# A four-layer graph stack: the start's load order, the last product in high and low parts, and (1 + eps) placed on adj's diagonal

**Profile.** The page is one execution under the profiler, slowest core; times in us unless marked ns, Lnnn a source line. Parts: engine busy times, 40 slices in busy tenths (PEclk is TensorE's granted clock), DMA queues, the critical chain, the costliest instruction groups (busy, mean ns, idle before and its releaser), DMA issues.

```text
span 4941.3 us, 108330 instructions
## 1 busy us (share of the span) xinstructions
PE 4754.5 (96%) x43520; PEld 3911.3 (79%) x43520; DVE 3248.0 (66%) x6560; ACT 2719.6 (55%) x5634; POOL 2386.0 (48%) x2138
## 2 busy tenths in 40 slices
PE   7999999999999999999999999999999999999998
PEld 5778787787878878788787778887788877887777
DVE  6749567494774947749486584865839568495673
ACT  5729356293662936628275382754828447183571
POOL 6437274372743727436183461825528255282641
PEclk9999999999999999999999999999999999999999
DMA  5132041320413204132031321303113041220410
GB/s 162 47 90 83 9 137 44 92 80 9 142 40 94 79 11 140 40 99 80 25 125 35 106 75 43 112 27 118 63 49 111 22 118 63 69 96 17 122 50 9
DMA packets 202276, 362.77 MB, mean 73 GB/s; under 512 B 26672, under 2 KB 127792, under 8 KB 201776
## 3 DMA queue, kind: packets, MB, share of 16 engines
q1 hardware_dynamic: 201776, 355.84, 23.2%
HBM read 104.08 MB, written 16.78 MB: 24 GB/s over the span
## 4 chain that ended last, share of the span: by engine, by line
PE 88%; DVE 5%; ACT 4%; POOL 2%; issue 1%; SPq 1%; DMA 0%; DVEq 0%; POOLq 0%
PE psum L1088 20%; PE psum L1065 11%; PE psum L1045 9%; PE psum L985 9%; PE psum L984 9%; PE psum L983 9%; PE psum L1129 5%; PE psum L1218 4%; PE psum L1003 4%; PE psum L1144 2%; PE psum L991 2%; PE psum L1158 2%; POOL rstd L464 1%; ACT xn L647 1%; ACT adjT_hi L605 1%; PE psum L1195 1%
## 5 line engine op out<-in xcount | busy, mean ns | idle before, releaser
L794 DVE CUSTOM_DVE_ANT_0 row<-psum,row,we_neg 128x1024 f32<-128x1024 f32 x1024 | 1303.3, 1274 | 35.8 <-DMA row<-adj_sided 22.2
L613 ACT ACTIVATE row<-row,neg_max 128x1024 f32<-128x1024 f32 x1024 | 1173.2, 1146 | 79.9 <-DVE neg_max L794 77.7
L1088 PE MATMUL psum<-ident,row 128*128 128x128 f32 x8192 | 1117.0, 281 | 10.0 <-ACT row L613 9.4
L1088 PEld LDWEIGHTS psum<-ident,row 128*128 128x128 f32 x8192 | 940.7, 144 | 193.4 <-issue 116.3
L514 POOL COPY row<-adj_sided 128x1024 f32 x768 | 786.4, 1045 | 232.6 <-PE psum L1088 225.6
L458 POOL TENSOR_SCALAR var_e<-mv 128x4 f32<-128x4 f32 x128 | 26.5, 207 | 1695.1 <-DVE mv L831 1695.1
L1045 PE MATMUL psum<-ks,qs 96*128 96x512 f32 x2048 | 740.6, 444 | 41.7 <-DVE neg_max L794 33.3
L804 DVE COPY pT<-psum 128x512 f32<-128x512 f32 x1024 | 703.0, 686 | 108.1 <-PE psum L1088 108.0
L623 ACT ACTIVATE pT<-psum 128x512 f32<-128x512 f32 x1024 | 598.8, 585 | 108.0 <-PE psum L1088 107.1
L983 PE MATMUL psum<-z_lo,adjT_hi 128*128 128x256 f32 x2048 | 600.1, 293 | 0.0
L985 PE MATMUL psum<-z_hi,adjT_lo 128*128 128x256 f32 x2048 | 579.7, 283 | 0.0
(11 more groups left out here) (128 smaller groups left out, 7352.7 us busy)
## 6 DMA issues: line engine op xcount, KB each, us to landing
row<-adj_sided SPq DMA_DIRECT2D x256, 512.0 KB, 3.0
adj_n<-in_adj_dram SPq DMA_DIRECT2D x64, 1024.0 KB, 7.1
x<-in_x_dram SPq DMA_DIRECT2D x32, 1024.0 KB, 6.1
ks<-k_hi SPq DMA_DIRECT2D x256, 128.0 KB, 2.6
qs<-q_hi SPq DMA_DIRECT2D x512, 64.0 KB, 2.5
ks<-k_lo SPq DMA_DIRECT2D x128, 128.0 KB, 2.6
qs<-q_lo SPq DMA_DIRECT2D x256, 64.0 KB, 2.0
out_dram<-y_out SPq DMA_DIRECT2D x32, 512.0 KB, 3.0
```

The lines of the kernel that those rows point to most:

```text
L613: nc.scalar.activation(row[:, u % ROW_SLOTS, :], row[:, u % ROW_SLOTS, :], ACT.Exp, scale=-1.0, bias=neg_max[:, u:u + 1], accum_out=row_su ...
L794: nc.vector.tensor_tensor_reduce(row[:, n % ROW_SLOTS, :], score_pair(n), row[:, n % ROW_SLOTS, :], we_neg[:, n % H:n % H + 1], 3e38, ALU. ...
L1088: last = nc.tensor.transpose(pT_bank(k)[:, i * P:(i + 1) * P], row[:, u % ROW_SLOTS, j * P:(j + 1) * P], ident)
```

**Old kernel.**

| | before |
|---|---|
| median of 3 runs | 4937.2 us (4931.84 to 4944.47) |
| profiled execution | 4943.11 us, span 4941.3 us |
| TensorE matmul busy | 4754.5 us, 96% of the span |
| VectorE / ScalarE / GpSimd busy | 66% / 55% / 48% |
| chain that ended last | PE 88%, DVE 5%, ACT 4%, POOL 2% |
| mean granted TensorE clock | 0.982 |

**Computes.**

```python
# layer 0: attention, 8 heads; scores = q k^T / sqrt(32) + adj * W_e, masked where adj is 0
x = _layernorm(x + attention(x, adj, adj, W_q, W_k, W_v, W_e, W_o))
# layer 1: softplus(xn @ W_self + (I - normalised adj) @ xn @ W_neigh)
x = _layernorm(x + spectral(x, adj, gamma, beta, W_self, W_neigh))
# layer 2: x + relu(adj @ h @ W_rel + b_rel + h @ W_root),  h = layer norm of x
x = _layernorm(x + conv(x, adj, W_rel, b_rel, W_root, ln_gamma, ln_beta))
# layer 3
aggregated = jnp.einsum('bnm,bmd->bnd', adj, x)
h = (1.0 + eps) * x + aggregated
h = jax.nn.relu(h @ W1 + b1)
x = _layernorm(x + (h @ W2 + b2))
```

**Patch.** There are three parts. At the start, the loads of adj tiles 1 to 3 of the first graph and the second stack of q are issued after the row copies of tile 0 instead of before them. In the last product, u and W2 are kept as high and low float32r parts and multiplied by three matmuls; ScalarE writes all eight high parts, ScalarE and VectorE write the full u, and VectorE the low parts. In layer 3, (1 + eps) is added to the diagonal blocks of adj transposed: GpSimd adds up the block and diag_eps, ScalarE writes the high part once layer 2's product is done, VectorE the low part, and the float32 matmuls with diag_eps are gone.

```diff
@@ SyncE: batch and start
+                    if b == 0 and t == 0:
+                        load_adj(0, 0, 1)
+                        stack_q(0, 0, 1)
+                        for i in range(2, NP):
+                            load_adj(0, 0, i)
...
             stack_q(0, 0, 0)
-            for i in range(1, NP):
-                load_adj(0, 0, i)
-            stack_q(0, 0, 1)
@@ GpSimd, after x2d
+                for half in range(NH):
+                    if half == 0:
+                        pool.wait_ge(adjT_lo_done.sem, adjT_lo_done.at(b, NT * NH))
+                    nc.gpsimd.tensor_tensor(diag_full[:, half, :, :], diagonal(adjT_hi[v].bitcast(F32), half),
+                                            diagonal(adjT_lo.bitcast(F32), half), ALU.add).then_inc(diag_sum.sem, 1)
+                    pool.wait_ge(diag_sum.sem, diag_sum.at(b, half + 1))
+                    nc.gpsimd.tensor_tensor(diag_full[:, half, :, :], diag_full[:, half, :, :],
+                                            diag_eps[:, :].unsqueeze(1).to_broadcast([P, TPH, P]), ALU.add)\
+                        .then_inc(diag_eps_sum.sem, 1)
@@ ScalarE, after project(b + 1, 0, q_hi)
                 act.wait_ge(conv_ps.sem, conv_ps.at(b, NP))
+                for half in range(NH):
+                    act.wait_ge(diag_eps_sum.sem, diag_eps_sum.at(b, half + 1))
+                    nc.scalar.activation(diagonal(adjT_hi[v], half), diag_full[:, half, :, :], ACT.Copy)\
+                        .then_inc(diag_hi.sem, 1)
...
-                for k in range(0, KT * NH, 2):
+                for k in range(KT * NH):
                     act.wait_ge(u_ps.sem, u_ps.at(b, k + 1))
-                    nc.scalar.activation(uT[:, k % KT, ...], bank[4 + k % 4][:, :], ACT.Relu, ...)
+                    nc.scalar.activation(uT_hi[:, k % KT, cols], bank[4 + k % 4][:, :], ACT.Relu,
+                                         bias=b1[:, k % KT:k % KT + 1]).then_inc(u_hi.sem, 1)
+                    if k % 2 == 0:
+                        nc.scalar.activation(u_raw[:, k % KT, cols], bank[4 + k % 4][:, :], ACT.Relu,
+                                             bias=b1[:, k % KT:k % KT + 1]).then_inc(u_act.sem, 1)
@@ VectorE, after the norm of layer 2, ahead of project(b + 1, 0, q_hi, q_lo)
+                for half in range(NH):
+                    dve.wait_ge(diag_hi.sem, diag_hi.at(b, half + 1))
+                    nc.vector.tensor_tensor(diagonal(adjT_lo, half), diag_full[:, half, :, :],
+                                            diagonal(adjT_hi[v].bitcast(F32), half), ALU.subtract)\
+                        .then_inc(diag_lo.sem, 1)
...
+                def u_low(k):
+                    dve.wait_ge((u_act, u_dve)[k % 2].sem, (u_act, u_dve)[k % 2].at(b, k // 2 + 1))
+                    dve.wait_ge(u_hi.sem, u_hi.at(b, k + 1))
+                    cols = slice((k // KT) * HALF, (k // KT + 1) * HALF)
+                    nc.vector.tensor_tensor(uT_lo[:, k % KT, cols], u_raw[:, k % KT, cols],
+                                            uT_hi[:, k % KT, cols].bitcast(F32), ALU.subtract).then_inc(u_lo.sem, 1)
+
+                for k in range(0, KT * NH, 2):
+                    u_low(k)
+                    dve.wait_ge(u_hi.sem, u_hi.at(b, k + 2))
+                    nc.vector.tensor_scalar(u_raw[:, (k + 1) % KT, ...], bank[4 + (k + 1) % 4], ..., ALU.add,
+                                            ALU.max).then_inc(u_dve.sem, 1)
+                    u_low(k + 1)
@@ TensorE
+                pe.wait_ge(diag_lo.sem, diag_lo.at(b, NH))
                 for k in range(CT * NH):
...
                     for j in range(NT):
-                        split_product(..., j == 0, False)
-                    for i in range(TPH):
-                        last = nc.tensor.matmul(bank[k][:, i * P:(i + 1) * P], cur[:, half * TPH + i, feats], diag_eps,
-                                                start=False, stop=i == TPH - 1)
+                        last = split_product(..., j == 0, j == NT - 1)
...
                         for c in range(KT):
-                            last = nc.tensor.matmul(bank[i][:, (t % 2) * D:(t % 2 + 1) * D],
-                                                    uT[:, c, t * P:(t + 1) * P], w2[:, c, :],
-                                                    start=c == 0, stop=c == KT - 1)
+                            last = split_product(bank[i][:, (t % 2) * D:(t % 2 + 1) * D],
+                                                 uT_hi[:, c, t * P:(t + 1) * P], uT_lo[:, c, t * P:(t + 1) * P],
+                                                 w2_hi[:, c, :], w2_lo[:, c, :], c == 0, c == KT - 1)
```

More of the change, by code:

```diff
@@ L92, in gnn_stack_kernel @@
         w1_lo = sb("w1_lo", [P, CT, HID], F32R)
-        w2 = sb("w2", [P, KT, D])
+        w2_hi = sb("w2_hi", [P, KT, D], F32R)
+        w2_lo = sb("w2_lo", [P, KT, D], F32R)
         brel_bc = sb("brel_bc", [P, D])
@@ L171, in gnn_stack_kernel @@
         w1_raw = at("w1_raw", m, [P, CT, HID], F32)
+        w2_raw = at("w2_raw", m + 4 * KB, [P, KT, D], F32)
         we_ge, we_sign, we_abs, we_floor, we_safe, we_inv, we_below = [at(f"we_step{i}", m + 8 * KB + 64 * i, [P, H], F32)
@@ L174, in gnn_stack_kernel @@
         eps_bc = at("eps_bc", m + 9 * KB, [P, 1], F32)
+        diag_full = at("diag_full", m + 64 * KB, [P, NH, TPH, P], F32)
         y_out = [at("y_out0", m + 64 * KB, [P, TPH, D], F32), at("y_out1", m + 60 * KB, [P, TPH, D], F32)]
@@ L181, in gnn_stack_kernel @@
         x2d = at("x2d", m + 56 * KB, [P, NT, D], F32)
-        uT = at("uT", m + 48 * KB, [P, KT, N], F32)
+        uT_hi = at("uT_hi", m + 48 * KB, [P, KT, N], F32R)
+        u_raw = at("u_raw", m + 32 * KB, [P, KT, N], F32)
+        uT_lo = at("uT_lo", m + 32 * KB, [P, KT, N], F32R)
         FIRST_K = (4, 6, 5, 7)
@@ L235, in gnn_stack_kernel @@
         consts = sem("consts")
-        w1_hi_done = sem("w1_hi_done")
-        w1_lo_done = sem("w1_lo_done")
+        w12_hi_done = sem("w12_hi_done")
+        w12_lo_done = sem("w12_lo_done")
         ident_zero = sem("ident_zero")
@@ L304, in gnn_stack_kernel @@
         b2_added = tally("b2_added", NT)
+        diag_sum = tally("diag_sum", NH)
+        diag_eps_sum = tally("diag_eps_sum", NH)
+        diag_hi = tally("diag_hi", NH)
+        diag_lo = tally("diag_lo", NH)
         h_ps = tally("h_ps", 4)
@@ L308, in gnn_stack_kernel, with diagonal @@
         u_ps = tally("u_ps", KT * NH)
+        u_hi = tally("u_hi", KT * NH)
         u_act = tally("u_act", KT * NH // 2)
         u_dve = tally("u_dve", KT * NH // 2)
+        u_lo = tally("u_lo", KT * NH)
         y3_ps = tally("y3_ps", NP)
         y_done = tally("y_done", NT)
+        def diagonal(t, half):
+            w = t.ap[0][0]
+            return bass.AP(t.tensor, t.offset + half * (NT * HALF + TPH * HALF), [[w, P], [HALF + P, TPH], [1, P]])
         def rows(t, pair):
@@ L335, in load_weights @@
                 n = 0
-                for dst, src in ((wo, W_oT), (w_rel, L2_W_rel), (w_root, L2_W_root), (w1_raw, L3_W1), (w2, L3_W2)):
+                for dst, src in ((wo, W_oT), (w_rel, L2_W_rel), (w_root, L2_W_root), (w1_raw, L3_W1), (w2_raw, L3_W2)):
                     sp.dma_start(dst, src.rearrange("(t p) n -> p t n", p=P)).then_inc(weights_in, 16)
@@ L701, in batch @@
                         .then_inc(h_hi.sem, 1)
-                for k in range(0, KT * NH, 2):
+                for k in range(KT * NH):
                     act.wait_ge(u_ps.sem, u_ps.at(b, k + 1))
-                    nc.scalar.activation(uT[:, k % KT, (k // KT) * HALF:(k // KT + 1) * HALF], bank[4 + k % 4][:, :],
-                                         ACT.Relu, bias=b1[:, k % KT:k % KT + 1]).then_inc(u_act.sem, 1)
+                    cols = slice((k // KT) * HALF, (k // KT + 1) * HALF)
[4 more added lines that the diff above has]
+                                             bias=b1[:, k % KT:k % KT + 1]).then_inc(u_act.sem, 1)
                 if has_next:
@@ L718, in _ @@
             act.wait_ge(weights_in, 16 * WEIGHT_DMAS)
-            nc.scalar.activation(w1_hi, w1_raw, ACT.Copy).then_inc(w1_hi_done, 1)
+            nc.scalar.activation(w1_hi, w1_raw, ACT.Copy).then_inc(w12_hi_done, 1)
+            nc.scalar.activation(w2_hi, w2_raw, ACT.Copy).then_inc(w12_hi_done, 1)
             act.wait_ge(k_stacked.sem, k_stacked.at(0, NH * STACK))
@@ L942, in batch @@
                                             ALU.subtract).then_inc(h_lo.sem, 1)
[L943 to L946, removed]
+                def u_low(k):
+                    dve.wait_ge((u_act, u_dve)[k % 2].sem, (u_act, u_dve)[k % 2].at(b, k // 2 + 1))
+                    dve.wait_ge(u_hi.sem, u_hi.at(b, k + 1))
+                    cols = slice((k // KT) * HALF, (k // KT + 1) * HALF)
+                    nc.vector.tensor_tensor(uT_lo[:, k % KT, cols], u_raw[:, k % KT, cols],
[3 more added lines that the diff above has]
+                    dve.wait_ge(u_hi.sem, u_hi.at(b, k + 2))
```

(28 more changed lines are left out.)

**Outcome.** The kernel now needs 1.1% less time.

| | before | after |
|---|---|---|
| median | 4938.02 us (4 runs, 4931.84 to 4944.47) | 4885.25 us (4 runs, 4879.15 to 4889.29) |
| ratio to before | | 0.9894, 95% interval 0.9875 to 0.9912 |
| profiled execution: time, span | 4943.11, 4941.3 us | 4889.29, 4887.5 us |
| PE / DVE / ACT / POOL busy | 4754.5 / 3248.0 / 2719.6 / 2386.0 us | 4666.6 / 3420.2 / 2818.2 / 2491.3 us |
| chain that ended last | PE 88%, DVE 5%, ACT 4%, POOL 2% | PE 81%, DVE 7%, ACT 4%, POOL 3% |

The kernel is 1.1% faster, 53 us, where 78 were forecast; 4885.25 us lies just above the forecast's range of 4836 to 4884 us. A "row operation" is VectorE's pass over one row tile of the attention's scores (L794 before, L834 after); the third of a graph is the first whose adj row comes by a copy that SyncE issues.

What follows compares the result with a forecast made beforehand. The prediction took TensorE to bound the kernel at all three places, on 88% of the chain of waits. It summed 16 x (3.56 + 2.1 - 1.4) + 10 = 78 us, so 4859 us, 8 in 10 between 4836 and 4884.

Steps and rivals of the forecast that it cites:

- Start: First graph: first row copy no longer behind three adj loads and twelve q copies, about 11 us, of which 10 counted.
- Diagonal: Layer 3's product with adj: four f32 products with diag_eps, 0.89 us in each of four banks, go: 3.56 us a graph.
- New wait ahead of the product with adj: Before layer 3's product with adj: diagonal's high part, then VectorE's low parts delay its start; 1.4 us a graph charged.
- Last product: Split last product: 13.83 us falls to 11.0 to 11.5; VectorE's tail shrinks less, so 2.1 us a graph counted.

**Why the prediction was right in direction and its gain too high.**

The main cause of the 53 us is TensorE's shorter product with adj: without its diagonal matmuls it takes 61.1 us less over the 16 graphs, of which 24.6 us come back as the wait ahead of it. With the diagonal matmuls alone put back the kernel took 4908.53 us against 4885.25. The earlier row copies in the first graph give another 10.8 us. The split last product is 37.4 us shorter too, but with it alone put back to float32 the kernel took 4892.29 us: at the hand-over to the next graph nearly all of it is lost again, and that is why the gain is 53 us and not 78.

- **Start** (forecast 10 us): right. Alone it measured 4928.46 us against 4935.82 (0.9979, 0.9966 to 0.9992, so 4 to 17 us), and the ninth row operation of the first graph came 10.8 us earlier in the trace of the whole change.
- **Diagonal** (forecast 3.56 us a graph): right, 61.1 / 16 = 3.82.
- **New wait ahead of the product with adj** (forecast 1.4 us a graph): right, 24.6 / 16 = 1.54, by the chain forecast: ScalarE's high part behind the last q copy, then VectorE's low part, the low parts of q and those of z.
- **Last product** (forecast: 2.3 to 2.8 us a graph saved on TensorE, 2.1 us left after what VectorE's tail keeps): the step that failed. TensorE saves 37.4 / 16 = 2.34 us, as estimated; the time from the end of the product to the next graph's first row operation (VectorE's pass over a row tile of the attention's scores) grows by 19.8 us in all, so 17.6 us or 1.1 us a graph are left, before the row copies below. The forecast let the high and low parts of u, priced at about 2.0 us for a pair of 2.75 us, hide under the preceding product. The last pair did not: in the second graph VectorE's part of it ran from 629.92 to 635.59 us, 5.7 us. The product began at 629.8 us, so a quarter of its 11.6 us later, near 632.7, VectorE could have begun on the output; it came to it at 635.51. A low part takes 0.69 us with nothing on GpSimd beside it; here the last two took 2.87 and 2.11 us, across the two tensor_tensors by which GpSimd prepares the next graph's mask and bias, and the mean was 1.30 us. With the preparation left out the mean was 0.78 us (only the first three of a graph, beside GpSimd's addition of b2, were above 0.69), and the end of the product to the next row operation took 8.52 us a graph instead of 9.45 (8.13 before the change).

  The Trainium skill, "SBUF — State Buffer", section "Who interferes with whom", has this as a rule: a VectorE instruction with two SBUF inputs contends with a GpSimd instruction that reads SBUF. The trace agrees with it in part: 0.69 us alone and 2.87 us across the tensor_tensor of 2.39 us, but two more low parts, inside a GpSimd tensor_scalar of 3.65 us that reads SBUF too, took 0.68 and 0.69 us.
- **What the prediction left out**: SyncE's queue, which it put at nothing. From the last bank of the product with adj it issues 36 copies, two loads and two stores ahead of the next graph's first row copy; this train does not shrink when TensorE does. Before the change its last copy of q was issued 3.4 to 5.8 us ahead of the first row operation, after it at most 3.7 us ahead. The third row operation is the first that needs a row copied by SyncE: the time from the first to it grew by 24.2 us over the graphs, of which 10.2 us are made good by the ninth, so 14.0 us are lost. Issuing twelve of the copies of q behind the row copies took the kernel from 4885.25 to 4868.43 us, with 11 us of it in these stretches. The train got longer as well: with the diagonal matmuls put back, SyncE's wait for the copies of k fell from 62.6 to 39.4 us (35.9 before the change). The shorter product with adj leaves less time between the loads of adj and those copies. That the overlap with the loads is what slows the copies is read from the order of the issues; no run moved the loads alone, so it is not shown.

The sum over the span, 61.1 - 24.6 + 37.4 - 19.8 - 14.0 + 10.8 = 50.9 us, and 2.9 us of small differences elsewhere make the 53.8 us between the two spans. The forecast's 78 us were 16 us too high for the last product (16 x 2.1 = 33.6 against 17.6 us) and 14 us for the row copies, and 4 us too low for the diagonal; the wait and the start come to another 1 us too high.

The two causes act one behind the other. With GpSimd freed of that preparation alone the time stayed at 4890.38 us, as first to third row operation grew (72.1 to 90.6 us) by at least what VectorE gained; with the queue eased as well it fell to 4848.01 us, inside the forecast's range. That kernel prepares neither mask nor bias for the first tile of graphs 2 to 16, so it is a measure of the cost and not a version to use.

**What to carry to other kernels.**

A matmul split into parts moves work to the engines that make the parts: price each part's operation beside what the other engines do in that very stretch, not by its time alone. When a stage shrinks, look at every queue whose length is fixed (here 40 DMAs issued one after the other) and that was done just in time before. Where two waits end close together, take both away in one run before one of them is called harmless.

**What the runs showed of the hardware.**

- A tensor_tensor of 128 x 512 float32 on VectorE with both inputs in SBUF took 0.69 us with no GpSimd operation beside it: so did each of 80 in the run that leaves the preparation out. Beside GpSimd it depended on the operation: 2.87 and 2.11 us across the tensor_tensors of 2.39 and 2.72 us, 1.57 us at the start of the tensor_scalar of 3.65 us, and 0.68 and 0.69 us later inside that same tensor_scalar. The GpSimd side pays too: adding b2 took 739 ns each before, 909 ns after, beside the first low parts of u, and 739 ns again with the last product alone put back to float32, which has no low parts.

```profile
L588 POOL TENSOR_TENSOR cur<-cur,b_bc 128x256 f32<-128x256 f32 x128 | 111.6, 909 | 521.3 <-PE psum L1041 521.3
```

- The first row copy of SyncE, which the third row operation of a graph waits for, took 3.8 us from issue to landing at each of the 15 hand-overs to a next graph before; after, behind two stores and the last copies of q, it took up to 6.2 us (chain of waits, kernel after, from the second graph to the third):

```profile
649.80 0.39 SPq L398
650.23 6.24 DMA row<-adj_sided
```
